# Softplus without a VectorE pass: the maximum of two bounds as a sum with a relu, on GpSimd and ScalarE

**Trace summary.** One profiled execution on the slowest core, in us unless ns is written; L12 is line 12 of the kernel. 1 busy time (PEld: TensorE's weight loads), 2 busy tenths in 40 slices (PEclk: granted clock), 3 DMA queues, 4 the chain that ended last, 5 costly groups with the idle time before them and its releaser, 6 DMA issues.

```text
span 2627.7 us, 35043 instructions
## 1 busy us (share of the span) xinstructions
PE 2049.6 (78%) x10936; PEld 1477.7 (56%) x10936; DVE 2263.1 (86%) x2395; ACT 1353.3 (52%) x2210; POOL 1576.7 (60%) x740
## 2 busy tenths in 40 slices
PE   4777878868787887878688796877978868778786
PEld 2455646555564555555466565656656556565565
DVE  3398989898998989899989979789798897988997
ACT  1555453644545364545447455474564745646453
POOL 0256656565656556475757657576575664765676
PEclk8888887988788787988699898898988988879798
DMA  2133434343343434343365645555556554564675
GB/s 70 55 118 104 147 110 137 114 133 126 117 131 100 143 113 136 115 131 124 124 202 191 195 158 183 186 188 190 169 178 195 183 181 157 190 197 158 198 228 160
DMA packets 189127, 396.34 MB, mean 151 GB/s; under 512 B 20800, under 2 KB 105088, under 8 KB 188928
## 3 DMA queue, kind: packets, MB, share of 16 engines
q1 hardware_dynamic: 183136, 384.90, 45.6%
q0 software_dynamic: 4096, 8.40, 1.0%
q10 hardware_dynamic: 1696, 0.60, 0.1%
HBM read 370.36 MB, written 23.46 MB: 150 GB/s over the span
## 4 chain that ended last, share of the span: by engine, by line
PE 30%; issue 26%; DVE 25%; POOL 11%; ACT 4%; DMA 2%; SPq 1%; DVEq 1%; POOLq 0%; ACTq 0%
DVE hs L896 9%; DVE b_ps L888 9%; PE side_ps L463 7%; POOL weighted L903 6%; PE y_ps L860 5%; PE b_ps L842 3%; PE side_ps L373 2%; PE side_ps L499 2%; POOL sorted_x L416 2%; PE side_ps L360 1%; PE side_ps L456 1%; PE side_ps L470 1%; PE side_ps L509 1%; POOL dt L922 1%; POOL sp_t L919 1%
## 5 line engine op out<-in xcount | busy, mean ns | idle before, releaser
L903 POOL TENSOR_TENSOR weighted<-hs,c_sb 128x1024 f32<-128x1024 f32 x512 | 1208.8, 2362 | 909.4 <-DVE hs L896 896.4
L896 DVE TENSOR_TENSOR_SCAN hs<-decay,b_ps 128x1024 f32<-128x1024 f32 x512 | 1168.4, 2282 | 43.6 <-POOL weighted L903 7.8
L888 DVE TENSOR_TENSOR b_ps<-u,b_ps 128x1024 f32<-128x1024 f32 x512 | 620.5, 1212 | 211.6 <-PE b_ps L842 207.3
L876 ACT ACTIVATE decay<-dt,A 128x1024 f32<-128x1024 f32 x512 | 582.6, 1143 | 120.2 <-DVE hs L896 119.9
L860 PE MATMUL y_ps<-ident,weighted 128*128 128x128 f32 x4096 | 623.2, 303 | 7.3 <-POOL weighted L903 5.7
L860 PEld LDWEIGHTS y_ps<-ident,weighted 128*128 128x128 f32 x4096 | 559.1, 159 | 105.2 <-issue 34.7
L842 PE MATMUL b_ps<-parts,spread 96*128 96x512 bf16 x1024 | 353.7, 431 | 194.9 <-DVE hs L896 187.6
L842 PEld LDWEIGHTS b_ps<-parts,spread 96*128 96x128 bf16 x1024 | 98.4, 110 | 357.5 <-DVE hs L896 231.3
L463 PE MATMUL side_ps<-xnT,conv_mm 128*128 128x512 f32 x512 | 244.9, 624 | 1.8 <-ACT probs L562 0.4
L373 PE MATMUL side_ps<-block_xT,expert 128*128 128x128 f32 x960 | 148.0, 304 | 23.2 <-ACT block_xT L388 16.6
L463 PEld LDWEIGHTS side_ps<-xnT,conv_mm 128*128 128x128 f32 x512 | 97.8, 201 | 106.7 <-issue 102.0
(11 more groups left out here) (168 smaller groups left out, 2738.9 us busy)
## 6 DMA issues: line engine op xcount, KB each, us to landing
c_sb<-c_rows SPq DMA_DIRECT2D x512, 512.0 KB, 3.8
expert<-in_experts SPq DMA_DIRECT2D x120, 578.0 KB, 4.6
block_x<-sorted_x SPq DMA_DIRECT2D x120, 64.0 KB, 3.4
sorted_y<-block_y SPq DMA_DIRECT2D x120, 64.0 KB, 3.5
x_tok<-in_x SPq DMA_DIRECT2D x8, 512.0 KB, 5.5
x_back<-in_x SPq DMA_DIRECT2D x8, 512.0 KB, 5.9
x<-x_back SPq DMA_DIRECT2D x8, 512.0 KB, 4.1
x_tok<-x SPq DMA_DIRECT2D x8, 512.0 KB, 7.0
```

The lines of the kernel that those rows point to most:

```text
L876: act.activation(decay[ka % 4][:, :], dt[p if own else 1 - p][:, c, :], ACT.Exp, scale=A[layer][:, c, n:n + 1]).then_inc(decay_ready, 1)
L888: dve.tensor_tensor(b_ps[k % 2][:, :], u[:, c, :], b_ps[k % 2][:, :], ALU.mult).then_inc(inject_ready, 1)
L896: dve.tensor_tensor_scan(hs[k % 2][:, :], decay[k % 4][:, :], b_ps[k % 2][:, :], 0.0, ALU.mult, ALU.add)\
L903: pool.tensor_tensor(weighted[k % 4][:, :], hs[k % 2][:, :], c_sb[k % 4][:, :], ALU.mult)\
```

**Starting point.**

| | before |
|---|---|
| time, median of 3 | 2627.82 us (2624.93 to 2635.23) |
| the profiled execution | 2629.54 us |
| its span | 2627.7 us |
| DVE busy | 2263.1 us, 86% |
| PE busy | 2049.6 us, 78% |
| POOL busy | 1576.7 us, 60% |
| ACT busy | 1353.3 us, 52% |
| DVE idle before the multiplication by u, ended by the matmul of B | 207.3 us |
| POOL idle before the weighting, ended by the scan | 896.4 us |

**Computes.**

```python
# layer 0
dt = jax.nn.softplus(einsum(dt_low, dt_proj_w) + dt_proj_b)
# layer 1
delta = jnp.clip(jax.nn.softplus(xl @ W_delta.T + b_delta), 0.0001, 10.0)
# both, per state n of 16 and channel i of 256, over 1024 steps
dA = jnp.exp(dt_t[:, :, None] * A[None])
h = h * dA + dt_t[:, :, None] * B_t[:, None, :] * x_t[:, :, None]
y = jnp.einsum('bin,bn->bi', h, C_t)
```

**Modification.** The maximum max(b, a) of the two bounds becomes b + relu(a - b). POOL subtracts b from a and adds b to the step size in unit 23 (first half) or 25 (second half), ACT takes the relu one unit later, and POOL adds the excess one unit after that. The subtraction of a small constant from the upper logarithm is moved into the bias of the logarithm. The first use of the step size and the clips of layer 1 come one to two units later, and two waits go by another counter.

```diff
-        S_PROJ, S_REST, S_SP, S_U = 15, 18, 19, 25
+        S_PROJ, S_REST, S_SP, S_U = 15, 18, 19, 27
...
         def sp_load_x(sp, layer, s, g):
-            at_least(sp, log_ready, CH * (g - 1) + 1)
+            at_least(sp, dt_ready, CH * (g - 1) + 1)
... ACT
             if k == S_NORM:
                 act.wait_ge(ln_step, 3 * g + 3)
+                at_least(act, dt_ready, CH * g)
...
                 if k == S_SP + 2 * c + 3:
                     act.wait_ge(shifted, n)
                     act.activation(sp_a[c], sp_t, ACT.Exp, scale=-GAMMA).then_inc(low_ready, 1)
+                if k == S_SP + 2 * c + 5:
+                    act.wait_ge(log_ready, n)
+                    act.activation(sp_a[c], sp_a[c], ACT.Relu).then_inc(excess, 1)
...
-                    act.activation(sp_e[c], sp_e[c], ACT.Ln, bias=1.0).then_inc(high_ln, 1)
+                    act.activation(sp_e[c], sp_e[c], ACT.Ln, bias=under_one[:, :]).then_inc(high_ln, 1)
... DVE
-                if k == S_SP + 2 * c + 4:
-                    dve.wait_ge(high_ln, CH * g + c + 1)
-                    dve.wait_ge(low_ready, CH * g + c + 1)
-                    dve.scalar_tensor_tensor(sp_e[c], sp_e[c], -LN_ERROR, sp_a[c], ALU.add, ALU.max).then_inc(log_ready, 1)
-            for c in range(CH):
-                if layer == 1 and k == S_SP + 2 * c + 6:
+                if layer == 1 and k == S_SP + 2 * c + 7:
                     dve.wait_ge(dt_ready, CH * g + c + 1)
                     dve.tensor_scalar(dt[q][:, c, :], dt[q][:, c, :], 1e-4, 10.0, ALU.max, ALU.min).then_inc(clipped, 1)
... POOL
                 if k == S_SP + 2 * c + 2:
                     pool.wait_ge(low_ln, CH * g + c + 1)
                     pool.tensor_tensor(sp_t, sp_t, sp_a[c], ALU.add).then_inc(shifted, 1)
-                if k == S_SP + 2 * c + 5:
-                    pool.wait_ge(log_ready, CH * g + c + 1)
-                    pool.tensor_tensor(dt[q][:, c, :], dt[q][:, c, :], sp_e[c], ALU.add).then_inc(dt_ready, 1)
+                if k == S_SP + 2 * c + 4:
+                    pool.wait_ge(high_ln, CH * g + c + 1)
+                    pool.wait_ge(low_ready, CH * g + c + 1)
+                    pool.tensor_tensor(sp_a[c], sp_a[c], sp_e[c], ALU.subtract).then_inc(log_ready, 1)
+                    pool.tensor_tensor(dt[q][:, c, :], dt[q][:, c, :], sp_e[c], ALU.add).then_inc(half_ready, 1)
+                if k == S_SP + 2 * c + 6:
+                    pool.wait_ge(excess, CH * g + c + 1)
+                    pool.wait_ge(half_ready, CH * g + c + 1)
+                    pool.tensor_tensor(dt[q][:, c, :], dt[q][:, c, :], sp_a[c], ALU.add).then_inc(dt_ready, 1)
```

More of the change, by code:

```diff
@@ L48 @@
 GAMMA = 0.5 / KAPPA
-LN_ERROR = 7e-8
 def at_least(eng, sem, value):
@@ L105, in build @@
         idle = sb("idle", [P, 2])
+        under_one = sb("under_one", [P, 1])
         small = sb("small", [P, 4, 2 * NS])
@@ L798, in build @@
         rest_ready = sem("rest_ready")
+        half_ready, excess = sem("half_ready"), sem("excess")
         ln_extra = sem("ln_extra")
@@ L1192, in _ @@
             link(dve.memset(ones_e[:, :], 1.0))
+            link(dve.memset(under_one[:, :], 1.0 - 2.0 ** -23))
             link(dve.memset(idle[:, :], 0.0))
@@ L1256 @@
 PREP_GAIN = PREP_ONES + CH + 1 + 2 * CH
-PREP_ALL = PREP_GAIN + 14 + 2 * CH + 4 + CH
+PREP_ALL = PREP_GAIN + 15 + 2 * CH + 4 + CH
 def kernel(**inputs):
```

**Effect.** Slower: a run takes 1.1% more time than it did.

The changed kernel took 2653.86 us (median of 4 runs, 2651.41 to 2666.46), the kernel before beside it 2626.53 us: a ratio of 1.0108, with a 95% interval of 1.0074 to 1.0141. It is slower by 27 us, or 1.1%.

The account below looks back on a forecast made before the run. It took VectorE to set the pace, with the scan held by GpSimd's weightings. Layer 0's loss of 8 to 16 us, layer 1's gain of 10 and a few for ScalarE summed to near zero, slightly up: 2635 us, range 2605 to 2662.

Parts of the forecast that it names:

- The chain: Layer 0, end of scan 23 to scan 28: ten GpSimd passes plus the scan, 26 us against 24.8 before; loses 8 to 16 us in all.
- The step that failed, in layer 1: Up to scan 29: twelve GpSimd passes, scan and 0.7 us clip, 31.3 us against 32.6 before; gains 10 us in all.
- 80.7 us: VectorE's two maximum passes over all 16 stretches, 5.0 us each; with nothing in their place the time would be about 2547 us.
- ScalarE's waits: ScalarE's 32 relus fit its idle time, but waiting for GpSimd within them can hold back the matmuls; a few microseconds added.
- Bunching: GpSimd gets four passes where it had two, three side passes each in units 23 and 25, at 2.36 us a pass.
- the side that was given 0.34: Chance that the whole kernel becomes slower by over 0.5%.
- the 0.42 for no change: Chance that the whole kernel's time stays within 0.5%.
- the two layers' terms: Whole kernel: layer 0 loses 8 to 16 us in all, layer 1 gains 10 us in all.

**Why the time fell in the range, and which term of the sum was mis-sized.**

**The main cause.** The kernel became 27 us slower because GpSimd became the engine that sets the pace in each softplus stretch. Beside its weightings it does eight passes in units 21 to 27 where it did four, about 2.36 us each, seven of them from unit 23 on, between weightings that the scan must wait for: from the end of scan 23 it has no gap until scan 28 (layer 0) or the last clip (layer 1). Taking the maximum off VectorE and putting nothing in its place made the kernel 33 us faster (2595.8 us); the work that took its place cost 58 us (2653.9 us). With one of GpSimd's three passes of units 23 and 25 left out the kernel took 2612.6 us, with one more 2719.8 us, so its passes cost little at first and at last nearly their whole length: in the traces going from four to six of them left a layer-0 stretch as it was, from six to eight made it 4.3 us longer (for 4.7 us of work), and from eight to ten 3.5 us (for 3.7 us). Freeing ScalarE of the relu and of the waits that came with it changed nothing (2656.7 us).

**The chain, right.** The prediction counted ten GpSimd passes from the end of scan 23 to the start of scan 28 in layer 0, 26 us with the scan, and a loss of 1 to 2 us for a stretch. The trace has 26.6 us there, GpSimd without a gap, and a loss of 1.8 us in five of seven stretches. The two added passes of a half on GpSimd took back all that VectorE gave up, as it said. Two details were off. From the end of scan 23 to scan 28 it is 24.3 us, not 23.6: in three of the five stretches the pass that forms u (VectorE) held up the last weighting, in the other two it waited behind it and ended last. And the stretch it compared with was called 0.9 us longer than usual for its second maximum, but in layer 0 that length was the usual one (3.36 to 3.38 us in six of the seven). The other two stretches lost 6.3 us, because the pass for u there took 8.0 and 8.7 us, for which the prediction had no term.

**The step that failed, in layer 1.** The prediction carried the chain on to the clip of the second half: twelve passes, the scan, and 0.7 us for the clip, 31.3 us up to scan 29, hence a gain of 1.3 us in each stretch. Measured were 34.6 us, a loss of 2.0 us. Of the 3.3 us between, 2.1 us are the clip, which took 2.83 us because GpSimd's weighting had begun 0.08 us ahead of it. This could have been read before the change: the clip of the second half took 2.82 to 2.84 us there as well, and 0.7 us was the time of the first half's clip. The other 1.2 us are GpSimd passes that VectorE's own passes held up (the twelve took 29.5 us, not 28.3). In eight stretches that is 26 us, more than the 19 us between the time named and the time measured.

**What the prediction left out.** It priced the VectorE passes that stayed as if nothing else changed for them. The passes for u went from 1.2 to 3.1 us in the mean, and the clips from 1.9 to 2.7 us, together 43.8 us more VectorE time in the profiled execution: over half of the 80.7 us saved, 14 us of it in those two passes for u. Even with no work put in place of the maximum they grew by 24 us. The second maximum had stood in front of the pass for u and had done the waiting for GpSimd. The shortest maximum took 1.2 us, most took 2.5 us and the second one in layer 0 3.4 us; what is above 1.2 us is that wait, and it stays when the pass goes. So 80.7 us was never the value of these passes; 33 us was.

**ScalarE's waits.** The few microseconds that the prediction added for ScalarE's waits weren't there: with ScalarE freed of them the kernel took 2656.7 us, and the multiplications waited 12 us less for the matmul of B and the scans 11 us more for the weighting.

**Bunching.** Three side passes in one unit are part of the loss, but only part: with GpSimd's eight passes spread over units 21 and 23 to 29 the kernel took 2644.3 us (2625.0 to 2651.0 in ten executions). The scans then waited 16 instead of 34 us for the weighting, while the passes for u and the clips stayed as long as in the changed kernel (94.9 us together). In its trace the layer-0 stretches without a long pass for u were as short as before the change, and a layer-1 stretch was 0.6 us longer than before, not 2.4 us. How the 27 us divide exactly between the scan's waits and the blocked VectorE passes stays open, as each turns into the other when one is moved: with the pass for u and the second clip put behind GpSimd's run the kernel took 2675.9 us.

The time, 2653.9 us, lies inside the range of 2605 to 2662 us but well above the 2635 us named, and on the side that was given 0.34, behind the 0.42 for no change. That it fell inside owes something to the range's width: of the two layers' terms one had the wrong sign.

**What to carry to other kernels.**

A pass moved to an engine with 60% busy is priced in the stretch where it lands: count what that engine must do there between two results that the pacing engine waits for, and compare the sum with the pacing engine's own time. Here VectorE passes that waited for GpSimd handed that wait on to the next pass of their kind when they were removed, so what a removal is worth has to be measured with nothing in its place. A pass that stands twice in a stretch has to be priced for each place: the two clips differed by 2.1 us. Adding and leaving out one pass of the suspected engine tells a chain that sets the pace (steps that grow to the full length of a pass) from a cost that each pass brings.

**What the runs showed of the hardware.**

In these traces a VectorE pass with two operands in SBUF, or the clip, didn't run beside a GpSimd addition or multiplication; it waited. The pass for u took 1.21 us where nothing was in its way and 1.7 to 8.7 us in the changed kernel, while the multiplications of u with a tile in PSUM stayed at 1.19 to 1.23 us and the scans, with one input in PSUM, at 2.27 to 2.29 us, whatever GpSimd did. The Trainium skill states this in "SBUF — State Buffer", section "Who interferes with whom": the one that issues first holds the shared ports for its whole instruction and the other is blocked. The trace agrees, with the 2.83 us of the clip that began 0.08 us after a weighting of 2.36 us. It goes the other way too: with the pass for u under way, two weightings took 5.64 us together.

Not expected was that a blocked VectorE pass need not get its turn when the GpSimd pass ends. In two layer-0 stretches the pass for u was held up through three GpSimd passes in a row (about 7 us, and 8 us with its own work; in one of the two also through the rest of a fourth), and ran only when GpSimd had nothing more to do; in the other stretches with the same order it got in between. What decides between the two stayed open; no run was made for it. The moment of its start alone doesn't: with one GpSimd pass more in units 23 and 25 it began 0.24 to 0.33 us after a GpSimd pass in five layer-0 stretches, and took 2.6 us in three of them and 9.5 us in two.
